# Gate product by sixteen SBUF transfers, GpSimd loads held to step events, first loads spread

## The chip, the core and the metric

The kernel runs on one core of a Trainium2 chip. The metric is the device time of one execution in microseconds. TensorE does the matrix products, VectorE (DVE) and ScalarE (ACT) everything elementwise, GpSimd (POOL) and SyncE (SP) mostly issue transfers.

## The reference

Two layers over x of 32 samples, each 128 x 512 in f32. Both add to their input.

```python
out = einsum('btc,oc->bto', x, W_base) + b_base
h = einsum('btc,erc->bter', x, As)                       # 8 experts, rank 16
x = x + out + einsum('bter,eor,be->bto', h, Bs, w) * 2.0

expert = argmax(cond_8, axis=-1)                         # one expert of 8 for each sample
up   = einsum('bsd,bhd->bsh', x, W_up[expert]) + b_up[expert]       # 512 -> 1024
gate = einsum('bsd,bhd->bsh', x, W_gate[expert]) + b_gate[expert]
x = x + einsum('bsh,bdh->bsd', silu(up) * gate, W_down[expert]) + b_down[expert]
```

## The kernel before

Every f32 product is made of three products of the parts of its operands: each operand is a high part (a ScalarE copy to `F32R`) and a low part (VectorE subtracts, line 675), and `product` (lines 897 to 901) multiplies high by high, high by low and low by high into one bank of PSUM. So each operand costs one ScalarE and one VectorE instruction ahead of its use. There are 2,880 such matrix products of 128 x 512, and nine on zeros ahead of them (`WARM`).

**First layer.** Eight groups of four samples, x laid with channels on partitions, in three buffers `xg`. For each group TensorE makes, for four blocks k of channels, the rank product `low_ps` (3 products) and the base product in four banks (12), then from the scaled `low` the last 12 products, which close the four banks: 72 in all. VectorE scales `low` by the weights of the experts, ScalarE makes `low_hi`, VectorE `low_lo`; VectorE also adds base, bias and x back into `xg` (line 739) and turns 32 x 32 blocks of it into `turned` (line 708). ScalarE stores `xg` as `x1_scratch`, SP stores `turned` as `nat_scratch` (four transfers of a quadrant, line 234) and loads the next group but two into the buffer freed. In group 0 VectorE also sorts the samples by expert (`sort_samples`) and writes a table (`make_table`) of the order, of one word for each step that says where the expert changes, and of the experts. SP waits for the table, then loads the first expert's twelve weight chunks of 512 KB (four, then two in each of groups 1 to 4) through a ring of four slots; ScalarE and VectorE split two chunks in each of groups 1 to 6 (`weights`). POOL loads the first bias after the first turn.

**Second layer.** 32 steps, one sample each, in sorted order; the experts make runs of 5, 4, 6, 6, 2, 2, 5 and 2 samples, starting at samples 0, 5, 9, 15, 21, 23, 25 and 30. For sample s TensorE runs four quarters of 12 products (up, gate, up, gate, each of 512 hidden columns; `quarter`, line 945) and then `down(s - 2)`, 24 products. ScalarE does silu, VectorE multiplies by the gate half (`gated`, line 774) into `hidden`, and turns 32 x 32 blocks into `hid_turned` (`turn_hidden`, line 783). To complete the transposition the four quadrants must be exchanged: SP stores `hid_turned` to `hid_scratch` in HBM (line 276) in step s, and in step s + 1 loads it back in four transfers, one for each quadrant, into the one buffer `hid_t` (line 285), which must wait until `hidden_low(s - 1)` has read it. In step s + 2 ScalarE and VectorE split it (`hidden_high` line 475, `hidden_low` line 791) for `down(s)`. VectorE seeds the bank of the down product with the residual `resid`, named `row` in the trace, loaded by SP in step s + 1 (`load_resid`, line 262), and the bias (`seed_down`, line 764). `turn_hidden(s, 0)` waits until the store of sample s - 1 has landed.

In VectorE's step s the order is: three middle chunks of new weights if the expert changed at s (`mid`), `seed_down(s - 2)`, `hidden_low(s - 2)`, `gated` and turn of half 0, four down chunks if it changed at s - 2 (`down`), the first two chunks if it changes at s + 1 (`ends`), x1's subtraction for s + 1, `gated` and turn of half 1, three more chunks of `ends`. Lines 827 and 837 count up semaphores where nothing is to be converted.

POOL loads the next expert's bias and first eight chunks (`UG`) once the five early ones of the current expert are split (line 374), and then the current one's four down chunks, each as its slot comes free: 7.3 MB in a row. For the second expert it waits for sample 1's x1 first.

Of the kernel before, what the change touches and what calls it, by code (L numbers as in the profile page):

```python
# [18 lines left out]
F32 = mybir.dt.float32  # L19
# [7 lines left out]
P = 128  # L27
# [23 lines left out]
WARM = 9  # L51
# [10 lines left out]
T_LEN = T_RUNS + 1  # L62


def program(nc, x_t, cond_row, cond_t, l0_w, l0_b, l1_w, l1_b, out):
    assert ER == P and S == P and G == 8 and CHUNKS == 12
    x1_dram = nc.dram_tensor("x1_scratch", (B, P, KD * S), F32, kind="Internal").ap()
    hid_dram = nc.dram_tensor("hid_scratch", (2, P, H), F32, kind="Internal").ap()
    nat_dram = nc.dram_tensor("nat_scratch", (B, NQ, QUAD, NQ, P), F32, kind="Internal").ap()

    with ExitStack() as ctx:
# [65 lines left out]
        x1_1, act_up, hidden_0, hidden_1 = over(xg_at, "early_", [D, N, N, N])  # L137
        x1, hidden = [x1_0, x1_1], [hidden_0, hidden_1]
        last_hid_t = place("last_hid_t", H, offset=xg_at)
        resid, result_0, result_1 = over(hs_at, "row_", [D, D, D])  # L140
        result = [result_0, result_1]

        hid_turned, hid_t = over(xg_at + 4 * GS * D, "late_", [H, H])
        x1_split = over(xs_at, "x1_split", [2 * D, 2 * D], F32R)
# [33 lines left out]
        hid_turn_done, hid_stored, hid_loaded = sem("hid_turn_done"), sem("hid_stored"), sem("hid_loaded")  # L178
        hid_hi_ready, hid_lo_ready = sem("hid_hi_ready"), sem("hid_lo_ready")
        resid_loaded, d_seeded, result_ready = sem("resid_loaded"), sem("d_seeded"), sem("result_ready")  # L180
        stored = [sem(f"stored{n}") for n in range(2)]
# [28 lines left out]
        def _(sp):  # L210
# [56 lines left out]
            def store(s, n):  # L267
# [3 lines left out]
                sp.dma_start(out[bass.ds(sample, 1)].rearrange("a t d -> t (a d)"), result[n][:, :]).then_inc(stored[n], 16)  # L271

            def store_turned_hidden(s, n):

                sp.wait_ge(hid_turn_done, s * 2 + 2)
                sp.dma_start(hid_dram[n], hid_turned[:, :]).then_inc(hid_stored, 16)

            def load_hidden(s, n, into, used):

                if used:  # L280
                    sp.wait_ge(hid_lo_ready, s)
                sp.wait_ge(hid_stored, s * 16 + 16)
                quads = hid_dram[n].rearrange("(i b) (j m) -> j b i m", i=NQ, j=NQ)
                for j in range(NQ):
# [743 lines left out]
```

## Time and profile before

| | us |
|---|---|
| median of 3 runs (lowest, highest) | 702.15 (701.76, 703.12) |
| the profiled execution | 703.93 |
| its span, first to last instruction | 702.2 |
| TensorE busy | 671.2 (96%), 2,889 products |
| VectorE busy | 364.6 (52%) |
| ScalarE busy | 297.9 (42%) |
| GpSimd busy | 54.0 (8%) |
| mean granted clock of TensorE | 0.985 |

Means of single instructions, as the trace has them: ScalarE copy of 128 x 512 0.63 us, of 128 x 1024 (a weight chunk, `hid_hi`) 1.06; VectorE subtraction or product of 128 x 512 0.69, of 128 x 1024 1.2; 32 x 32 transposition of 128 x 512 0.71; scale of `low` 0.69; add into `xg` 0.75. One of these on the first partition alone, 32 elements, takes 0.17.

The trace is read in this order: the granted clock, then the waits of the engine that bounds, then the timeline around each of them. A matrix product is pipelined: the trace gives it 0.39 us, while the next starts after less. Where a row ends in brackets, the engine was idle before it for so long, and what is named released it. Names are those of the tiles: `early` and `late` are the buffers laid over the first layer's x (x1 odd, act_up, hidden; hid_turned, hid_t), `row` is the residual or the result. `DVEq` is VectorE's sequencer.

### The profile page before, as it was taken

To read this page: it belongs to the slowest core of one execution; us is meant where nothing else is said; L and a number is where in the kernel's file an instruction comes from. 1 tells how busy PE (TensorE), PEld (TensorE's weight loads), DVE (VectorE), ACT (ScalarE), POOL (GpSimd) and SP (SyncE) were. 2 spreads that over 40 slices of the span, in tenths; PEclk is the share of its full clock that TensorE was granted. 3 is DMA by queue.
4 is the path that set the end of the run, shared out by engine and by line. 5 is a ranking of instruction groups with operands and counts; after the bars stand their busy time and mean duration, and the time that the engine had idled before them with its cause. 6 is when DMAs were issued, how large, how long until landed. Compare 5 with 4: busy or idle time off the path is not lost.

```text
span 702.2 us, 11431 instructions
## 1 busy us (share of the span) xinstructions
PE 671.2 (96%) x2889; PEld 547.8 (78%) x2889; DVE 364.6 (52%) x495; ACT 297.9 (42%) x432; POOL 54.0 (8%) x109
## 2 busy tenths in 40 slices
PE   8997999998899999999999999999998989999987
PEld 5875888876688878887888878888876877888865
DVE  5848676543236435634633725436547474536533
ACT  4123223313236445725434625335456573535522
POOL 0000000002000300120000300000403031100000
PEclk9998999999999999999999999999998999999999
DMA  8198788548733983397343595333888879653241
GB/s 270 61 346 264 250 254 255 143 128 308 201 141 105 346 296 119 140 373 257 111 128 111 218 364 164 105 130 109 315 297 320 306 286 333 206 207 105 91 131 48
DMA packets 78276, 146.49 MB, mean 209 GB/s; under 512 B 7090, under 2 KB 42931, under 8 KB 76339
## 3 DMA queue, kind: packets, MB, share of 16 engines
q1 hardware_dynamic: 59184, 83.12, 37.2%
q0 software_dynamic: 13888, 54.53, 21.2%
q10 hardware_dynamic: 5186, 8.67, 3.5%
q14 instruction: 15, 0.11, 0.0%
q8 instruction: 3, 0.05, 0.0%
HBM read 104.35 MB, written 41.94 MB: 208 GB/s over the span
## 4 chain that ended last, share of the span: by engine, by line
PE 60%; DMA 16%; DVE 9%; issue 6%; SPq 5%; ACT 2%; DVEq 2%; ACTq 0%
PE bank L899 20%; PE bank L900 20%; PE bank L901 20%; DMA row<-nat_scratch 11%; DVE w_lo L675 3%; DVE hid_split L795 2%; DMA xg<-x_t 2%; DMA late<-hid_scratch 2%; SPq L285 2%; SPq L234 1%; DMA hid_scratch<-late 1%; SPq L206 1%; DVE early L781 1%; DVE xg L739 1%; ACT w_hi L511 1%
## 5 line engine op out<-in xcount | busy, mean ns | idle before, releaser
L899 PE MATMUL bank<-w_hi,x_split 128*128 128x512 f32 x520 | 202.6, 390 | 3.8 <-DVE x_split L675 3.8
L901 PE MATMUL bank<-w_hi,x_split 128*128 128x512 f32 x520 | 202.3, 389 | 0.0
L900 PE MATMUL bank<-w_lo,x_split 128*128 128x512 f32 x520 | 202.3, 389 | 0.0
L463 ACT ACTIVATE bank<-bias 128x512 f32 (+1 forms) x128 | 76.4, 598 | 111.5 <-DVE early L781 98.9
L899 PEld LDWEIGHTS bank<-w_hi,x_split 128*128 128x128 f32 x520 | 97.6, 188 | 25.4 <-DVE x_split L675 3.8
L899 PE MATMUL bank<-w_hi,hid_split 128*128 128x512 f32 x248 | 100.3, 404 | 16.0 <-DVE w_lo L675 8.9
L901 PEld LDWEIGHTS bank<-w_hi,x_split 128*128 128x128 f32 x520 | 97.6, 188 | 20.3
L900 PEld LDWEIGHTS bank<-w_lo,x_split 128*128 128x128 f32 x520 | 97.6, 188 | 20.1
L900 PE MATMUL bank<-w_lo,hid_split 128*128 128x512 f32 x248 | 99.0, 399 | 0.0
L901 PE MATMUL bank<-w_hi,hid_split 128*128 128x512 f32 x248 | 98.5, 397 | 0.0
L769 DVE TENSOR_TENSOR bank<-row,bias 128x512 f32<-128x512 f32 x32 | 22.4, 700 | 127.4 <-DMA row<-nat_scratch 88.9
L479 ACT ACTIVATE hid_split<-late 128x1024 fp32r<-128x1024 f32 x31 | 32.9, 1062 | 131.0 <-PE bank L901 79.2
L781 DVE TENSOR_TENSOR early<-bank,early 128x512 f32<-128x512 f32 x64 | 43.9, 687 | 74.6 <-PE bank L901 73.5
L675 DVE TENSOR_TENSOR w_lo<-raw,w_hi 128x1024 fp32r<-128x1024 f32 x54 | 63.2, 1211 | 22.0 <-ACT w_hi L511 20.0
L899 PEld LDWEIGHTS bank<-w_hi,hid_split 128*128 128x128 f32 x248 | 47.9, 193 | 29.7 <-issue 7.3
L899 PE MATMUL bank<-x_hi,l_hi 128*128 128x512 f32 x160 | 63.1, 395 | 0.9 <-DVE x_lo L675 0.9
L900 PE MATMUL bank<-x_lo,l_hi 128*128 128x512 f32 x160 | 63.0, 394 | 0.0
L901 PE MATMUL bank<-x_hi,l_lo 128*128 128x512 f32 x160 | 62.9, 393 | 0.0
L901 PEld LDWEIGHTS bank<-w_hi,hid_split 128*128 128x128 f32 x248 | 48.1, 194 | 10.4
L493 ACT ACTIVATE early<-bank 128x512 f32<-128x512 f32 x64 | 37.8, 590 | 43.1 <-PE bank L901 43.1
L900 PEld LDWEIGHTS bank<-w_lo,hid_split 128*128 128x128 f32 x248 | 48.2, 194 | 9.8
L398 ACT ACTIVATE x_hi<-xg 128x512 fp32r<-128x512 f32 x32 | 19.9, 630 | 77.6 <-PE bank L901 60.1
(89 smaller groups left out, 599.7 us busy)
## 6 DMA issues: line engine op xcount, KB each, us to landing
raw<-l_w POOLq DMA_DIRECT2D x42, 512.0 KB, 8.6
raw_late<-l_w POOLq DMA_DIRECT2D x42, 512.0 KB, 12.3
hid_scratch<-late SPq DMA_DIRECT2D x32, 512.0 KB, 2.8
late<-hid_scratch SPq DMA_DIRECT2D x124, 128.0 KB, 2.9
nat_scratch<-turned SPq DMA_DIRECT2D x32, 256.0 KB, 4.5
bias<-l_b POOLq DMA_DIRECT2D x8, 1024.0 KB, 5.4
row<-nat_scratch SPq DMA_DIRECT2D x32, 256.0 KB, 3.0
out<-row SPq DMA_DIRECT2D x32, 256.0 KB, 2.1
```

The costliest lines, as they stand in the source:

```text
L285: sp.dma_start(into[j * QUAD:(j + 1) * QUAD, :].rearrange("b (i m) -> b i m", i=NQ), quads[j]).then_inc(hid_loaded, 16)
L398: nc.scalar.activation(xk(x_hi, k), xk(xg[n], k), ACT.Copy).then_inc(x_hi_ready, 1)
L463: nc.scalar.activation(q_ps[q][:, :], bias[:, bass.ds((run % 2) * BIAS + q * N, N)], ACT.Copy).then_inc(q_seeded, 1)
L479: nc.scalar.activation(hid_hi[:, :].rearrange("p (k i a) -> p i k a", k=KH, i=NQ), hid_t[:, :].rearrange("p (i k a) -> p i k a", k=KH, i=N ...
L493: nc.scalar.activation(act_up[:, :], q_ps[2 * half][:, :], ACT.Silu).then_inc(silu_ready, 1)
L675: return nc.vector.tensor_tensor(lo, whole, hi.bitcast(F32), ALU.subtract)
L769: nc.vector.tensor_tensor(d_ps[n][:, :].rearrange("t (k i a) -> t k i a", k=KD, i=NQ), resid[:, :].rearrange("t (i k a) -> t k i a", k=KD, ...
L781: nc.vector.tensor_tensor(hidden[half][:, :], q_ps[2 * half + 1][:, :], act_up[:, :], ALU.mult).then_inc(h_ready, 1)
L795: nc.vector.tensor_tensor(hid_lo[:, :].rearrange(by_quad, k=KH, i=NQ), hid_t[:, :].rearrange("p (i k a) -> p i k a", k=KH, i=NQ), hid_hi[: ...
L899: nc.tensor.matmul(dst, still_hi, moving_hi, start=first and not onto, stop=False, skip_group_check=onto)
L900: nc.tensor.matmul(dst, still_hi, moving_lo, start=False, stop=False, skip_group_check=onto)
L901: return nc.tensor.matmul(dst, still_lo, moving_hi, start=False, stop=last, skip_group_check=onto)
```

## The change

1. **The exchange.** `hid_scratch` is gone. In step s, after the second turn, SP moves the sixteen 32 x 256 blocks of `hid_turned` straight into `hid_t`, which is now two buffers, even and odd (`exchange`). A step has no hidden load ahead of its other transfers. `turn_hidden(s, 0)` waits until the sixteen of sample s - 1 have landed (`hid_moved`).
2. **Buffers.** `hidden` and `result` are one buffer each instead of two. x1's split for even samples lies over `xg`'s first buffer, no more over `x_hi` and `x_lo`, so for sample 0 it is made on ScalarE as soon as group 6 is stored and turned, and on VectorE ahead of the last group's adds.
3. **GpSimd.** The table has a row `T_START`, four operations more on VectorE, with the sample at which each run starts. The loads of the next expert's bias and chunks wait until the sample ahead of the current run has been exchanged, and the down chunks until the run's first sample has. For the second expert five chunks go ahead of the bias, and three wait for sample 0's exchange. The first bias waits for group 2's turn.
4. **First loads.** The first expert's chunks are two in each of groups 0 to 5, behind that group's store and x load. ScalarE issues sample 1's x1 load, after its first silu.
5. **Rank product first.** From group 1 on all four rank products precede the base products, and ScalarE and VectorE make `low`'s parts after the first block of the next x instead of after the third.
6. Eleven products on zeros, not nine.

```diff
-WARM = 9
+WARM = 11
@@ SyncE, first layer
-            for c in range(FIRST_RING):
-                load_chunk(first, c)
             for g in range(G):
                 store_turned(g)
                 if g + XB < G:
                     load_x(g + XB, g % XB, g // XB + 1)
-                for c in range(2 * g + 2, 2 * g + 4):
-                    if FIRST_RING <= c < CHUNKS:
+                for c in range(2 * g, min(2 * g + 2, CHUNKS)):
+                    if c >= FIRST_RING:
                         wait_converted(c - FIRST_RING)
-                        load_chunk(first, c)
+                    load_chunk(first, c)
@@ SyncE, steps
-            def store_turned_hidden(s, n):
+            def exchange(s, n, used):
+                if used:
+                    sp.wait_ge(hid_lo_ready, s - 1)
                 sp.wait_ge(hid_turn_done, s * 2 + 2)
-                sp.dma_start(hid_dram[n], hid_turned[:, :]).then_inc(hid_stored, 16)
-            def load_hidden(s, n, into, used):
-                if used:
-                    sp.wait_ge(hid_lo_ready, s)
-                sp.wait_ge(hid_stored, s * 16 + 16)
-                quads = hid_dram[n].rearrange("(i b) (j m) -> j b i m", i=NQ, j=NQ)
-                for j in range(NQ):
-                    sp.dma_start(into[j * QUAD:(j + 1) * QUAD, :].rearrange("b (i m) -> b i m", i=NQ), quads[j]).then_inc(hid_loaded, 16)
+                for i in range(NQ):
+                    for j in range(NQ):
+                        sp.dma_start(hid_t[n][j * QUAD:(j + 1) * QUAD, i * QUAD * KH:(i + 1) * QUAD * KH],
+                                     hid_turned[i * QUAD:(i + 1) * QUAD, j * QUAD * KH:(j + 1) * QUAD * KH]).then_inc(hid_moved, 16)
@@ SyncE, def step
-                if start != 0:
-                    load_hidden(s - 1, 1 - n, hid_t, start != 1)
...
-                store_turned_hidden(s, n)
+                exchange(s, n, start is None or start >= 2)
@@ GpSimd
-            pool.wait_ge(turn_done, GS)
+            pool.wait_ge(turn_done, 3 * GS)
...
                 pool.wait_ge(raw_early_free, EARLY)
-                pool.wait_ge(raw_mid_free, MID)
...
+                for c in range(EARLY):
+                    load_chunk(expert, c)
                 load_bias(expert, BIAS)
-                for c in range(UG):
+                pool.wait_ge(raw_mid_free, MID)
+                pool.wait_ge(hid_moved, 16 * NQ * NQ)
+                for c in range(EARLY, UG):
                     load_chunk(expert, c)
...
+                    start = pool.value_load(table[0:1, bass.ds(r + T_START, 1)], min_val=1, max_val=B)
                     with pool.If(runs > r + 1):
                         expert = entry(pool, T_EXPERT, r + 1, E - 1)
-                        wait_converted(EARLY - 1, r)
+                        pool.wait_ge(hid_moved, start * 16 * NQ * NQ)
...
                     expert = entry(pool, T_EXPERT, r, E - 1)
+                    pool.wait_ge(hid_moved, start * 16 * NQ * NQ + 16 * NQ * NQ)
                     for c in range(UG, CHUNKS):
@@ ScalarE, def step, and ahead of the steps
                 silu(s, 0, start != 0)
+                if start == 0:
+                    for m, stores in enumerate((3, 4, 2)):
+                        act.wait_ge(x1_stored[m], 16 * stores)
+                    sample = entry(act, T_SAMPLE, 1, B - 1)
+                    act.dma_start(x1[1][:, :], x1_dram[bass.ds(sample, 1)].rearrange("a p n -> p (a n)")).then_inc(x1_loaded[1], 16)
...
             low_high(G - 1)
+            act.wait_ge(x1_stored[0], 16 * 3)
+            act.wait_ge(turn_done, (G - 1) * GS)
+            x1_high(0, 0, used=False)
             act.wait_ge(x1_made, (G - 1) * KD + 1)
             seed(0, 3, 0)
-            act.wait_ge(x_used, G * KD)
-            x1_high(0, 0, used=False)
@@ VectorE, def group and def turn_hidden
+                else:
+                    x1_low(0, 0)
                 for m in range(KD):
-                    if last and m == 1:
-                        x1_low(0, 0)
...
-                if half == 0:
-                    dve.wait_ge(hid_stored, s * 16)
+                if half == 0 and not first:
+                    dve.wait_ge(hid_moved, s * 16 * NQ * NQ)
```

What moves, as the program's order shows it. SyncE at the end of the first layer's group 0: `raw` is a weight chunk, `xg` a group of x. Before, the last of the four chunks and on:

```order
L220 DMA raw<-l_w 128x1024
L234 DMA nat_scratch<-turned 32x16x128 x4
L228 DMA xg_60<-x_t 128x2048
L234 DMA nat_scratch<-turned 32x16x128 x4
L228 DMA xg_61<-x_t 128x2048
L220 ISA
L220 DMA raw<-l_w 128x1024
```

After, from the load of the table's entry on:

```order
L207 ISA x2
L235 DMA nat_scratch<-turned 32x16x128 x4
L229 DMA xg_60<-x_t 128x2048
L221 ISA
L221 DMA raw<-l_w 128x1024
L221 ISA
L221 DMA raw<-l_w 128x1024
L235 DMA nat_scratch<-turned 32x16x128 x4
L229 DMA xg_61<-x_t 128x2048
```

The four chunks ahead of group 3's x (`xg_60`) are gone, and two stand behind it.

SyncE in the loop of steps, the end of an even step and the beginning of the odd one. `row` is residual or result, `late` the turned hidden and `hid_t`. Before:

```order
L264 DMA row_82<-nat_scratch 128x512
L275 ISA
L276 DMA hid_scratch<-late_85 128x1024
L206 ISA
L206 TENSOR_LOAD table
L206 ISA x2
L271 ISA
L271 DMA out<-row_83 128x512
L282 ISA
L285 DMA late_86<-hid_scratch 32x4x256 x4
```

After:

```order
L263 DMA row_80<-nat_scratch 128x512
L276 ISA
L279 DMA late_84<-late_83 32x256 x16
L207 ISA
L207 TENSOR_LOAD table
L207 ISA x2
L270 ISA
L270 DMA out<-row_81 128x512
```

Sixteen transfers stand where one store stood, and the four loads of the next step are gone.

## Rows read from the trace of the kernel before

**Rows 1.** Waits of TensorE: us in total, times, longest.

```profile
PE bank L899 <- DVE w_lo L675: 8.9, 3, 4.0
...
PE bank L899 <- DVE low_lo L675: 5.5, 2, 4.7
...
PE bank L899 <- DVEq L837: 3.4, 4, 1.1
...
PE bank L899 <- DVEq L827: 1.2, 1, 1.2
```

**Rows 2.** Timeline of TensorE: start, duration, count; in brackets idle before, releaser.

```profile
10.44 0.40 PE L899 MATMUL bank<-x_hi,l_hi 128*128 128x512 f32 x1
10.67 0.40 PE L900 MATMUL bank<-x_lo,l_hi 128*128 128x512 f32 x1
...
60.63 0.80 PE L899 MATMUL bank<-low_hi,l_hi 128*128 128x512 f32 x1 [4.69 <-DVE low_lo L675]
...
65.50 0.40 PE L899 MATMUL bank<-x_hi,l_hi 128*128 128x512 f32 x1
...
148.02 0.50 PE L899 MATMUL bank<-w_hi,x_split 128*128 128x512 f32 x1 [0.71 <-DVE x_split L675]
...
161.41 0.50 PE L899 MATMUL bank<-w_hi,x_split 128*128 128x512 f32 x1 [2.22 <-DVE x_split L675]
...
173.44 0.49 PE L899 MATMUL bank<-w_hi,x_split 128*128 128x512 f32 x1 [0.86 <-DVE x_split L675]
...
187.12 0.49 PE L899 MATMUL bank<-w_hi,hid_split 128*128 128x512 f32 x1 [2.50 <-DVE hid_split L795]
...
194.29 0.39 PE L899 MATMUL bank<-w_hi,x_split 128*128 128x512 f32 x1
...
255.38 0.50 PE L899 MATMUL bank<-w_hi,hid_split 128*128 128x512 f32 x1 [1.09 <-DVEq L837]
...
540.33 0.80 PE L899 MATMUL bank<-w_hi,hid_split 128*128 128x512 f32 x1 [3.02 <-DVE w_lo L675]
```

**Rows 3.** Stretches: length, busy of five engines, granted clock, DMA share, GB/s.

```profile
60.00:66.00 6.00, 5.37 (x15) 4.25 (x16) 3.73 (x6) 2.27 (x3) 0.00 (x0) 0.58 0.96 322
...
160.00:180.00 20.00, 17.73 (x77) 14.36 (x78) 6.08 (x9) 6.99 (x12) 4.75 (x9) 1.00 0.95 328
```

**Rows 4.** Chain that ended last: start, us, what.

```profile
43.95 12.10 DMA xg<-x_t
...
163.21 8.61 DMA hid_scratch<-late
...
239.65 12.52 DMA row<-nat_scratch
```

**Rows 5.** Timeline of VectorE.

```profile
32.05 0.41 DVE L666 TENSOR_TENSOR wide<-wide,sort_rows 1x256 f32<-1x256 f32 x1
...
33.59 2.47 DVE L708 STREAM_TRANSPOSE turned<-xg 128x512 f32<-128x512 f32 x4
...
38.54 0.69 DVE L675 TENSOR_TENSOR low_lo<-low,low_hi 128x512 fp32r<-128x512 f32 x1
...
147.88 2.06 DVE L739 SCALAR_TENSOR_TENSOR xg<-bank,base_b,xg 128x512 f32<-128x512 f32 x3
...
159.10 0.71 DVE L788 STREAM_TRANSPOSE late<-early 128x512 f32<-128x512 f32 x1 [4.56 <-DMA nat_scratch<-turned]
...
252.53 0.70 DVE L769 TENSOR_TENSOR bank<-row,bias 128x512 f32<-128x512 f32 x1 [12.71 <-DMA row<-nat_scratch]
```

**Rows 6.** Timeline of SyncE's queue.

```profile
171.84 1.75 SPq L285 DMA_DIRECT2D late<-hid_scratch  x4
```

**Rows 7.** Timeline of GpSimd.

```profile
161.37 3.46 POOL L334 DMA_DIRECT2D raw<-l_w  x6
...
227.59 0.53 POOL L340 DMA_DIRECT2D bias<-l_b  x1 [61.60 <-DVEq L695]
```

**Rows 8.** DMA issues of the page: count, KB each, median us to landing.

```profile
late<-hid_scratch SPq DMA_DIRECT2D x124, 128.0 KB, 2.9
```

More of the change, by code:

```diff
@@ L134, in program @@
         assert at[0] <= nc.sbuf_usable_end, (at[0], nc.sbuf_usable_end)
[L137 to L144, printed above, removed]
+        x1_split_0, = over(xg_at, "x1_split_even", [2 * D], F32R)
+        x1_1, act_up = over(xg_at + 4 * 2 * D, "early_", [D, N])
+        resid, result, hidden = over(hs_at, "row_", [D, D, N])
+        hid_turned, hid_t_0 = over(xg_at + 4 * GS * D, "late_", [H, H])
+        x1_split_1, = over(xs_at, "x1_split_odd", [2 * D], F32R)
+        hid_t_1, = over(xs_at + 4 * 2 * D, "hid_t_odd", [H])
+        hid_t = [hid_t_0, hid_t_1]
+        x1, x1_split = [x1_0, x1_1], [x1_split_0, x1_split_1]
         hid_hi, hid_lo = over(xs_at + 4 * 4 * D, "hid_split", [H, H], F32R)
@@ L426, in group @@
             def group(g, n, loaded, weights=None):
-                for k in range(KD - 1):
+                for k in range(KD):
                     if k == 0:
@@ L714, in group @@
                     sort_samples()
-                elif not last:
-                    for k in range(KD - 2):
-                        x_low(g + 1, (n + 1) % XB, k)
                 dve.wait_ge(low_done, g + 1)
@@ L731, in group @@
                 if not last:
-                    for k in range(0 if first else KD - 1, KD):
+                    for k in range(0 if first else 1, KD):
                         x_low(g + 1, (n + 1) % XB, k)
+                else:
+                    x1_low(0, 0)
                 for m in range(KD):
-                    if last and m == 1:
-                        x1_low(0, 0)
                     dve.wait_ge(base_done, g * KD + (m + 1))
@@ L860, in step @@
                     dve.wait_ge(nat_stored, 16 * NQ * G)
-                turn_hidden(s, 0)
+                turn_hidden(s, n, 0, start == 0)
                 switch(word, s, down=() if start is not None and start < 3 else range(UG, CHUNKS), ends=() if last else range(0, 2), before=before)
@@ L865, in step @@
                 gated(s, 1, start == 0)
[L866 removed]
+                turn_hidden(s, n, 1)
                 if not last:
@@ L903, in group, with low_part @@
             def group(g, n, first=False):
+                def low_part(k):
+                    a = slice(k * L0C, k * L0C + ER)
+                    got = product(low_ps[:, :].rearrange("p (s t) -> p s t", s=GS), l0_hi[:, a], l0_lo[:, a],
+                                  xk(x_hi, k), xk(x_lo, k), k == 0, k == KD - 1)
+                    if k == KD - 1:
+                        got.then_inc(low_done, 1)
+                if not first:
+                    pe.wait_ge(low_scaled, g)
+                    for k in range(KD):
+                        pe.wait_ge(x_lo_ready, g * KD + (k + 1))
+                        low_part(k)
                 for k in range(KD):
@@ L907, in group @@
                         pe.wait_ge(l0_lo_ready, k + 1)
[L908 to L916 removed]
+                        pe.wait_ge(x_lo_ready, k + 1)
+                        low_part(k)
                     for m in range(KD):
```

89 lines of the change are left out of this document (40 added, 49 removed).

## The prediction

> **What bounds the kernel now.** I read the granted clock first, then who waits for whom on TensorE, then TensorE's timeline around each wait, and only then the other engines there. TensorE is the bound: 2,880 matrix products at one every 0.227 us (starts at 10.44 and 10.67) [rows 2] are 653 us. The span is 702.2, so 49 us can be argued about. What is not start and tail is waits, and the low clock behind some of them. A bracket in [rows 2] is idle time; as a product lasts 0.39 but the next starts after 0.227, a wait costs its bracket plus 0.16. Where the next stage's first row is shown, the low clock is read too: 12 products from 60.63 to 65.50 took 4.87 and not 2.72, so 2.15 more, with a granted clock of 0.58 there [rows 3]; 24 from 187.12 to 194.29 took 7.17 and not 5.44, 1.73 more.
>
> The waits, by place:
> - group 2, before the rank products at 60.63: 4.69 + 0.16, and 2.15 of low clock: **7.0**;
> - group 1, the second of the two `low_lo` waits [rows 1]: 5.5 − 4.7 = 0.8, some 1.0 with its 0.16;
> - start of sample 0, 1 and 2 (148.02, 161.41, 173.44): 0.9, 2.4, 1.0; before the first down product (187.12): 2.7 + 1.7. Together **8.7**;
> - four waits for DVEq L837 and one for L827 [rows 1], all at the down products one step behind a change of expert (255.38 is the first): 3.4 + 1.2 + 5 × 0.16, and about 0.1 each of slow restart: **5.9**;
> - three waits for `w_lo` [rows 1], 8.9 us, one at 540.33 [rows 2]: down weights converted late, the last after sample 29's products.
>
> **First loads and group 2.** Group 3's x load is issued at 43.95 and takes 12.10 [rows 4], to 56.05; ScalarE stands in front of it and has `low_high(2)` behind it. Ahead of it in SP's queue are 2 MB of weights, and beside it 1.3 MB of biases from POOL. After the change the queue has first the natural store, then this load, then two chunks; the biases wait for group 2's turn. I count: turn 0 ends at 33.59 + 2.47 = 36.1 [rows 5]; the table grows by four operations, two of 256 elements at 0.41 as L666 [rows 5] and two small ones, 1.3 us with gaps, so 37.4. Then 1 MB store and 1 MB x at 0.33 MB/us [rows 3] (2 us to start) are in by 46 to 48, and two chunks by 50. ScalarE converts them (two at 1.0; durations of single instructions are in the table of the profile), VectorE follows (1.2), then 0.7 scale, 0.6 `low_hi`, 0.7 `low_lo`: 54 to 54.5. TensorE wants it at 55.7. So the wait goes, with 1 us in hand. What it costs elsewhere: `store_x1(1)` stands behind the two conversions on ScalarE and leaves near 51, not 43; group 4's x follows by 61, against 64 when it is wanted. Three or four groups run late by falling amounts, none by more than they have.
>
> Group 1 does not gain. The rank product goes first, but VectorE is in the table and turn until 37.4; then scale 0.7, one x subtraction, `low_lo`: 39.4. Before, it ended at 38.54 + 0.69 = 39.2 [rows 5]. Two more warm-up products may bring the clock up sooner in group 0, but the sort on VectorE ends just before the first rank product is scaled, so this is taken away there and again by the table; zero, between 0 and 0.5. Sum of the front: 7.0 − 0.1 = **6.9**.
>
> **Samples 0 to 2.** With x1 split for sample 0 ahead of the last group's adds, and in a place of its own, 0.9 goes. The adds then run 1.6 earlier (the three at 147.88 stand behind that subtraction [rows 5]), and so the natural store, for which VectorE waits until 159.10 [rows 5]: 157.4. Turn 0.7, x1 subtraction 0.7: sample 1 starts at 158.9, with a wait of 0.9 where 158.0 was wanted. ScalarE's own issue of sample 1's x1 is in by 155 and is not last.
>
> Sample 2 is where it is given back. `turn_hidden(1, 0)` waits for the move of sample 0. Before, that was one store of 0.5 MB, issued at 163.21 and landed 8.61 later [rows 4], among POOL's burst (a bias, then chunks from 161.37, six in 3.46 us [rows 7]). By its issue some 2.8 MB stood ahead; at 0.33 MB/us [rows 3] this is how long they take. The same holds for 256 KB of `row` at 239.65: 12.52, until the burst of 227.59 was over [rows 4, 7]. So in a burst a transfer of SP lands when about what was issued ahead of it has moved. Now POOL starts at 158.2 with five chunks and a bias, 3.7 MB; the sixteen transfers start at 160.3, one each 0.44 (four of L285 took 1.75 [rows 6]), end at 167.3, and everything, 4.7 MB, is in at 172 to 173. Sample 2 then starts near 173.6, 3.8 behind its due time, with some 1.9 of low clock, as after 2.50 at 187.12. But the down product of sample 0 has all it needs, and its 4.4 are gone. Sample 3 starts at 191.9 where it was 194.3 (both with the same end of group 7). Sum: **2.3**, between 0 and 8.7.
>
> The page "DMA: Bandwidth & Descriptors" of the Trainium skill, section "Queues, rings and completion order", says that a DMA engine goes round between the queues that have work, a packet from each. By that the store at 163.21 should have had half of the rate and landed in about 5 us; the trace has 8.61, so the measurement speaks for my count, and the rule remains as a rival below.
>
> **Steady steps.** Count from the end of a sample's four quarters. Hidden is turned at +1.5, sixteen issues end at +8.6, the last lands 2.9 later as the quadrant loads did [rows 8]: +11.5. VectorE asks for it at 5.4 + 5.4 + 0.9 = +11.8, just behind. If late it delays the next turn, the x1 subtraction and the second product, and TensorE stands only if the move ends later than about +20. SP has 7.0 + 3 × 0.4 to issue in a step of 16.3. So zero, while an issue stays under (20.3 − 1.5 − 2.9)/16 = 1.0.
>
> **Changes of expert.** The row at 252.53 tells the wait: VectorE stood 12.71 for `row` [rows 5], whose load was issued behind the hidden loads and behind 7.3 MB of POOL. Now POOL starts when the move of the sample before has landed, +12 instead of +6, and after eight chunks waits again. SP issues `row` at about +13, since it no longer has the hidden load's wait in front; 2 to 3 MB are ahead, it lands near +20 to +22, and is wanted at +24 and tolerated to +29. All five go: **5.9**, between 3 and 5.9. Of the cover: the down chunks come last, at +38; in the runs of two samples they are wanted at +43. The three `w_lo` waits stay: the one at 540.33 is three middle and then four down chunks on VectorE in one step; nothing of it is moved.
>
> **Rivals.**
> (a) The round of the queues holds for the sixteen transfers: the first move lands by 169, sample 2 waits 1, no low clock. 5 more, 682.
> (b) `row` still lands with the end of the burst, or group 2's chunks come 3 us later than I count: half of either term is lost: 691 to 696. For it: one late transfer at 239.65 took 12.52.
> (c) The sixteen issues slow down. Each is its own descriptor job, and in a burst a full ring could hold SP. Beyond 1.0 us each (2.3 times the row's 0.44) the move ends after +20, and each of 30 steps is longer by the excess: at 1.1 us 16 × 0.1 = 1.6 per step, 48 in all, 48 − 15: 735. The mechanism turns the result at about 1.03. Against it: 0.44 in the row, and the same number of 1 KB pieces as before. The same page (section "Anatomy of one DMA") gives a fixed cost of about 2 us for each DMA; were that serial, 32 us would exceed a step. The quadrant loads of [rows 6, 8], issued 0.44 apart and landed 2.9 after, overlap, so here it is a latency.
> (d) POOL's new waits bind: the chunks come late for the two-sample runs (wanted at +43, in at +38) and two waits of 5 us appear: 692 to 697 with the rest won; with (b) too, no change.
>
> **How the numbers follow.** 6.9 + 2.3 + 5.9 = 15.1. The profiled execution has 703.93 (span 702.2 and 1.7 around it): 688.8. The median of the three runs is 1.8 below it: **687.0**. Chances: this 0.60 (684 to 691), (a) 0.15, (b) and (d) 0.15, no change 0.03, (c) 0.07. The range leaves out (c), no change and the ends of the others: 681 to 695. Faster by over 0.2% 0.90, within 0.2% (what a measurement can tell) 0.03, slower 0.07.
>
> **What would show it.** Right: no `low_lo` wait over 2 us; a new wait of 3 to 5 at sample 2, ended by x1's subtraction after the first move; the first down product without a wait; no L837 or L827 waits of 1 us; the `w_lo` waits as before. Wrong: SP's issues over 1 us; the turn of hidden ahead of every second product waiting; a longer `w_lo` wait near 535; rank products of group 2 still late.

## The result, and the profile after

| | before | after |
|---|---|---|
| median of 4 runs (lowest, highest), us | 702.12 (701.76, 703.12) | 717.39 (717.03, 718.51) |
| ratio (95% interval) | | 1.0218 (1.02 to 1.0236) |
| profiled execution, and its span | 703.93, 702.2 | 717.59, 715.9 |

The forecast was 687.0 with a range of 681 to 695; the changed kernel is 15.3 us slower than before. It was to be 15.1 faster, so 30 us have to be found. Lines moved: the subtraction (675) is now 682, the turn of hidden (788) 791, the counts (837, 827) 840 and 830, the sixteen transfers are line 279, POOL's chunks 324 and bias 330 and 334.

TensorE's waits after, in total, times, longest, for [rows 1]:

```profile
PE bank L899 <- DVE w_lo L682: 10.1, 3, 4.8
PE bank L899 <- DVE x_split_even L682: 7.1, 1, 7.1
PE bank L899 <- DVEq L840: 3.1, 5, 1.5
PE bank L899 <- DVEq L830: 2.2, 3, 1.3
PE bank L899 <- DVE x_lo L682: 1.9, 1, 1.9
...
PE bank L899 <- DVE low_lo L682: 1.2, 2, 0.9
PE bank L899 <- DVE x_split_odd L682: 0.3, 1, 0.3
```

`low_lo` has shrunk from 5.5 to 1.2 and `w_lo` is much as it was. The waits on the counts, which were to go, stand: eight with 5.3 us where five had 4.6. One wait for x1's split takes 7.1. All idle stretches from the first product on are together 27.6 us where they were 28.95, counted as the prediction counts them: each bracket with its 0.16 and about 0.1 of slow restart. The low clock's cost beyond that is 9.6 where it was 10.0. So waits do not make the kernel slower; they only failed to get shorter.

What made it slower is in the products that wait for nothing. TensorE's timeline in the second layer, start and duration, after:

```profile
143.22 0.40 PE L900 MATMUL bank<-w_lo,x_split_even 128*128 128x512 f32 x1
143.46 0.40 PE L901 MATMUL bank<-w_hi,x_split_even 128*128 128x512 f32 x1
143.69 0.40 PE L899 MATMUL bank<-w_hi,x_split_even 128*128 128x512 f32 x1
...
145.56 0.40 PE L901 MATMUL bank<-w_hi,x_split_even 128*128 128x512 f32 x1
```

and before:

```profile
199.95 0.39 PE L900 MATMUL bank<-w_lo,x_split 128*128 128x512 f32 x1
200.18 0.39 PE L901 MATMUL bank<-w_hi,x_split 128*128 128x512 f32 x1
200.41 0.39 PE L899 MATMUL bank<-w_hi,x_split 128*128 128x512 f32 x1
...
202.22 0.39 PE L901 MATMUL bank<-w_hi,x_split 128*128 128x512 f32 x1
```

The first and the last of each fence are ten products apart: 2.34 us after and 2.27 before. Averaged over the trace the interval is 0.2333 and 0.2267 us. In the first layer of the changed kernel the interval is still 0.227. The granted clock is the same; the windows (length, five engines, clock, DMA share, GB/s) after and before:

```profile
143.00:146.00 3.00, 3.00 (x14) 2.43 (x13) 2.14 (x4) 0.60 (x1) 0.00 (x0) 1.00 0.75 252
```

```profile
200.00:203.00 3.00, 3.00 (x15) 2.49 (x14) 1.91 (x3) 0.95 (x2) 0.00 (x0) 1.00 0.66 193
```

The second layer has 2,304 products, and 2,304 × 0.0067 = 15.4 us; added up over the intervals of the trace it is 15.0 (before 0.4). With the first product 1.0 us later (7.45, not 6.48) and 1.8 less of waits and low clock, 14.6 + 1.0 − 1.8 = 13.8 is the whole difference of the spans, 13.7. The 1.0 is no effect of the change that is shown: the first product starts between 6.4 and 7.7 us in the traces of all the kernels here, in those of the kernel before with nothing changed but the places too.

Now the step that the prediction called steady. This is SyncE's queue after, for [rows 6]:

```profile
154.56 11.17 SPq L279 DMA_DIRECT2D late<-late  x16
...
172.99 10.11 SPq L279 DMA_DIRECT2D hid_t_odd<-late  x16
...
236.91 10.19 SPq L279 DMA_DIRECT2D hid_t_odd<-late  x16
```

Sixteen issues take 10.1 to 11.2 us, 0.63 to 0.70 each, not 7.0. The page's issues (count, KB each, median us to landing), for [rows 8]:

```profile
late<-late SPq DMA_DIRECT2D x256, 32.0 KB, 1.9
hid_t_odd<-late SPq DMA_DIRECT2D x256, 32.0 KB, 1.9
```

The chain after, for [rows 4]: start, us, what. In a burst of POOL the last piece of a move takes 5 to 6 us, otherwise 1.8:

```profile
165.13 5.11 DMA late<-late
...
246.51 6.00 DMA hid_t_odd<-late
...
264.78 1.83 DMA late<-late
```

VectorE after, for [rows 5]:

```profile
170.33 0.71 DVE L791 STREAM_TRANSPOSE late<-row 128x512 f32<-128x512 f32 x1 [10.51 <-DMA late<-late]
...
252.53 0.71 DVE L791 STREAM_TRANSPOSE late<-row 128x512 f32<-128x512 f32 x1 [5.17 <-DMA hid_t_odd<-late]
...
323.51 0.71 DVE L791 STREAM_TRANSPOSE late<-row 128x512 f32<-128x512 f32 x1 [5.88 <-DMA hid_t_odd<-late]
```

and TensorE, for [rows 2]:

```profile
57.14 0.50 PE L899 MATMUL bank<-low_hi,l_hi 128*128 128x512 f32 x1 [0.34 <-DVE low_lo L682]
...
171.84 0.79 PE L899 MATMUL bank<-w_hi,x_split_even 128*128 128x512 f32 x1 [7.15 <-DVE x_split_even L682]
...
252.81 0.50 PE L899 MATMUL bank<-w_hi,hid_split 128*128 128x512 f32 x1 [0.77 <-DVEq L840]
...
323.79 0.50 PE L899 MATMUL bank<-w_hi,hid_split 128*128 128x512 f32 x1 [1.47 <-DVEq L840]
...
547.09 0.62 PE L899 MATMUL bank<-w_hi,hid_split 128*128 128x512 f32 x1 [2.64 <-DVE w_lo L682]
...
698.73 0.76 PE L899 MATMUL bank<-w_hi,hid_split 128*128 128x512 f32 x1 [4.81 <-DVE w_lo L682]
```

The last wait for `w_lo`, which is 698.73 here, was in the kernel before:

```profile
686.22 0.75 PE L899 MATMUL bank<-w_hi,hid_split 128*128 128x512 f32 x1 [3.99 <-DVE w_lo L675]
```

At 252.81 and 323.79 TensorE starts a down product 0.3 us after VectorE's turn starts: the turn had stood 5.17 and 5.88 us for the move of the sample before, and behind it in VectorE's program is the `switch` that counts `down_ready` up (L840), for which TensorE waits. Seven of the eight waits for a count look like this, behind a turn that stood 4.3 to 5.9 us for a move; ahead of the eighth, at 305.25, the turn had not stood, and VectorE came late from three chunks of new weights. VectorE's page line has both: 712 ns a turn, and 79.1 us of idle time ahead of the 64, 53.6 of it for moves into the odd tile:

```profile
L791 DVE STREAM_TRANSPOSE late<-row 128x512 f32<-128x512 f32 x64 | 45.6, 712 | 79.1 <-DMA hid_t_odd<-late 53.6
```

### The profile page after: what moved, and what is told of

The parts are those of the page before. It is cut to its first block, busy times and chain, and to the rows that moved or that the text cites. A ratio compares the mean times of both kernels' runs of the same rounds, so it can differ in the third digit from the quotient of the medians.

```text
span 715.9 us, 11808 instructions
## 1 busy us (share of the span) xinstructions
PE 685.3 (96%) x2891; PEld 547.3 (76%) x2891; DVE 365.0 (51%) x499; ACT 300.0 (42%) x432; POOL 54.3 (8%) x109
## 4 chain that ended last, share of the span: by engine, by line
PE 43%; SPq 18%; DVE 12%; DMA 12%; issue 11%; DVEq 3%; ACT 1%; POOLq 0%; POOL 0%; ACTq 0%
SPq L279 16%; PE bank L899 15%; PE bank L901 14%; PE bank L900 14%; DMA hid_t_odd<-late 5%; DVE w_lo L682 4%; DMA bias<-l_b 3%; DVE row L784 2%; DVE late L791 1%; DMA late<-late 1%; DMA raw<-l_w 1%; DVE hid_split L798 1%; DVE xg L742 1%; DMA nat_scratch<-turned 1%; SPq L235 1%
## 5 line engine op out<-in xcount | busy, mean ns | idle before, releaser
L899 PE MATMUL bank<-w_hi,hid_split 128*128 128x512 f32 x248 | 101.7, 410 | 15.4 <-DVE w_lo L682 10.1
L899 PE MATMUL bank<-w_hi,x_split_even 128*128 128x512 f32 x264 | 105.3, 399 | 7.1 <-DVE x_split_even L682 7.1
L900 PE MATMUL bank<-w_lo,x_split_even 128*128 128x512 f32 x264 | 105.0, 398 | 0.0
L901 PE MATMUL bank<-w_hi,x_split_odd 128*128 128x512 f32 x264 | 104.4, 396 | 0.0
L901 PE MATMUL bank<-w_hi,x_split_even 128*128 128x512 f32 x256 | 101.7, 397 | 0.0
L899 PE MATMUL bank<-w_hi,x_split_odd 128*128 128x512 f32 x256 | 101.3, 396 | 0.3 <-DVE x_split_odd L682 0.3
L900 PE MATMUL bank<-w_lo,x_split_odd 128*128 128x512 f32 x256 | 101.2, 395 | 0.0
L791 DVE STREAM_TRANSPOSE late<-row 128x512 f32<-128x512 f32 x64 | 45.6, 712 | 79.1 <-DMA hid_t_odd<-late 53.6
L784 DVE TENSOR_TENSOR row<-bank,early 128x512 f32<-128x512 f32 x64 | 44.0, 687 | 67.7 <-PE bank L901 67.7
L899 PEld LDWEIGHTS bank<-w_hi,hid_split 128*128 128x128 f32 x248 | 48.0, 194 | 31.8 <-DVE w_lo L682 6.2
L899 PEld LDWEIGHTS bank<-w_hi,x_split_even 128*128 128x128 f32 x264 | 50.0, 189 | 19.7 <-issue 7.6
L900 PEld LDWEIGHTS bank<-w_lo,x_split_even 128*128 128x128 f32 x264 | 50.0, 190 | 12.0
L901 PEld LDWEIGHTS bank<-w_hi,x_split_odd 128*128 128x128 f32 x264 | 49.6, 188 | 12.0
```

Source lines behind the costliest of these rows:

```text
L784: nc.vector.tensor_tensor(hidden[:, :], q_ps[2 * half + 1][:, :], act_up[:, :], ALU.mult).then_inc(h_ready, 1)
L791: nc.vector.transpose(hid_turned[:, :].rearrange("p (j k a) -> p k j a", j=NQ, k=KH)[:, half * KD:(half + 1) * KD], hidden[:, :].rearrange ...
L899: nc.tensor.matmul(dst, still_hi, moving_hi, start=first and not onto, stop=False, skip_group_check=onto)
L900: nc.tensor.matmul(dst, still_hi, moving_lo, start=False, stop=False, skip_group_check=onto)
L901: return nc.tensor.matmul(dst, still_lo, moving_hi, start=False, stop=last, skip_group_check=onto)
```

## The experiments

The kernels ran on three chips (e1 to e8 on one, e9 to e12 on the second, e13 to e16 on the third). Each ratio is to the kernel before on the same chip, with a 95% interval; it can differ by some 0.2% from the quotient of the two medians. Where two kernels of different chips are compared, the ratios count.

**The place of the operands.** The table of before has 73 words, 292 bytes, and is laid in 320; the row `T_START` makes it 324, laid in 352. Everything placed behind it, the splits of x1 and of hidden among it, moved by 32 bytes against `w_hi` and `w_lo`, which lie ahead of it. In the kernel before, the distance from `w_hi` to the splits is 186,880 = 365 × 512 bytes. The changed kernel has its even split of x1 at a new place, over `xg`, and that too is 32 bytes more than a multiple of 512 away. So each kernel here makes the table longer and changes nothing else: by 8 words (32 bytes) as below, and by 16, 32, 64 and 128 words in the others.

```diff
-T_LEN = T_RUNS + 1
+T_LEN = T_RUNS + 1 + 8
```

> The kernel before with eight unused entries behind the table (32 bytes); everything placed behind the table in SBUF (x1, the first layer's weights, x, the splits of x1 and of hidden) lies 32 bytes further, the weight splits w_hi and w_lo ahead of it stay. Address theory: the changed kernel's slower products in the second layer (one each 0.2333 us, not 0.2267) come from this shift alone, so this kernel has 0.2333 there too: 2304 x 0.0067 = 15.4 us more, some 717. Rival (the sixteen transfers, or the new places of the buffers, slow the products): unchanged, 702.

> The kernel before with sixteen unused entries behind the table, a shift of 64 bytes. If it is the alignment to 64 bytes that counts: 0.2267 us a product and 702. If any shift counts (a conflict of particular addresses): more than 0.2267, up to 717.

> The kernel before with 32 unused entries behind the table: what lies behind it moves by 128 bytes, where 32 and 64 both gave 0.2333 us a product in the second layer. Alignment theory (the stationary operand of the second layer, the splits of x1 and of hidden, must lie on 128 bytes, or at the same place within 128 bytes as the weights it is multiplied with): 0.2267 and 702. Rival (an address beyond which it is slow, or any other place than the old one): 0.2333, 711 to 713.

> The kernel before with 64 unused entries, a shift of 256 bytes. If the place within 256 bytes counts: 0.2267 us a product, 702 to 703. If it is 512: 0.2333 or between, 705 to 707.

> The kernel before with 128 unused entries behind the table: a shift of 512 bytes for all behind it, against the weight splits that stay. In the kernel before the splits of x1 and of hidden lie a multiple of 512 bytes behind w_hi; shifts of 32, 64 and 128 gave the slower products, a shift of everything by 32 did not. If the place within 512 bytes of the one operand against the other counts: 0.2267 us a product, 702. If only the old distance is fast, whatever the multiple: 0.2333, 707 to 712.

And one in which the weights move with the splits:

```diff
-        at = [(nc.sbuf_base + 31) // 32 * 32]
+        at = [(nc.sbuf_base + 31) // 32 * 32 + 32]
```

> The kernel before with every buffer 32 bytes further, the weight splits too. If the place of one operand against the other within 128 bytes counts, this is as before: 0.2267 us a product in both layers, 702. If each operand must itself lie on 128 bytes: 0.2333 in the second layer, 711, and the first layer (whose operands were both moved by 32 in the earlier kernel and stayed at 0.2267) tells nothing new.

| kernel before, splits moved by | us | ratio | interval of second-layer products |
|---|---|---|---|
| 32 | 711.65 | 1.0128 (1.0095 to 1.0161) | 0.2333 |
| 64 | 713.21 | 1.0132 (1.0101 to 1.0164) | 0.2333 |
| 128 | 707.05 | 1.0075 (1.0053 to 1.0096) | 0.2333, later 0.2324 |
| 256 | 704.12 | 1.0007 (0.9985 to 1.0029) | 0.2267 |
| 512 | 703.32 | 0.9995 (0.9976 to 1.0014) | 0.2267 |
| 32, weights too | 703.18 | 1.0016 (1.0005 to 1.0028) | 0.2267 |

TensorE's timeline with 32 bytes, the first and the last again ten products apart, 2.34 us:

```profile
200.00 0.40 PE L900 MATMUL bank<-w_lo,x_split 128*128 128x512 f32 x1
200.23 0.40 PE L901 MATMUL bank<-w_hi,x_split 128*128 128x512 f32 x1
...
202.34 0.40 PE L901 MATMUL bank<-w_hi,hid_split 128*128 128x512 f32 x1
```

So the interval hangs on the place of the splits relative to the weights: 0.2267 where their distance has moved by 0, 256 or 512 bytes, and longer for 32, 64 and 128. Other distances were not tried. It isn't the length of the table, nor, as far as one shift of everything by 32 bytes shows, the absolute place. Why it is so, and why 128 is a little better, was not found. The price in this kernel is 9 to 11 us and not 15: waits shrink when TensorE asks later (25.5 us of idle time with 32 bytes, 28.95 before), and in that trace the low clock behind them costs some 6 us less, 2 of these at the first products, where executions differ anyhow.

**The same in the changed kernel.**

> The changed kernel with eight unused entries more behind the table, so that what lies behind it is shifted by 64 bytes against the kernel before, not by 32. Address theory: 0.2267 us a product in the second layer, 717.4 - 15.4 = 702. Rival (transfers or the new buffers): 0.2333 stays, 717.

> The changed kernel with 24 unused entries more, so that what lies behind the table is moved by 128 bytes against the kernel before. Alignment theory: 0.2267 us a product in both layers; of the 15.1 us of slower products some are cover for the waits behind the exchange, as in the kernel before moved by 32 bytes, where 9 to 11 us came out: 704 to 708, with longer waits at the changes of expert and, if the exchange cannot end within a step of 16.3, waits elsewhere. Rival: 717.

> The changed kernel with a shift of 512 bytes instead of 32. By the same rule 0.2267 us a product in the second layer, 15 us less work for TensorE; but the sixteen transfers then fill more of the shorter step, and waits behind them grow: 702 to 708. If the rule is wrong: 717.

With 64, 128 and 512 bytes instead of 32: 717.56, 715.0 and 715.05 us (ratios 1.0214, 1.019, 1.016; the last 1.0119 to 1.02). The idea of e3, that a multiple of 64 would do, fell, and so did that of e5 and e7, that 128 would. With 512 the interval is back at 0.2267, 14 us of TensorE's time, but the kernel wins only 2.3 by the medians and 4 by the ratios, where 9 to 15 were expected. Its waits tell why:

```profile
PE bank L899 <- DVE w_lo L682: 12.6, 3, 6.5
PE bank L899 <- DVEq L840: 8.1, 6, 2.0
PE bank L899 <- DVE x_split_even L682: 7.6, 1, 7.6
PE bank L899 <- DVEq L830: 4.7, 3, 1.9
```

Idle time grew from 27.6 to 41.3 us, 7.5 of it at the counts (12.8 after 5.3). The slow products had only covered a second limit. The kernels e11, e12, e14 and e15 are made from e10, where the first is out of the way.

**The count ahead of the turn.** VectorE's `switch`, which counts `down_ready` up, goes ahead of `turn_hidden(s, n, 0)`; all sixteen transfers stay. Where the expert changes, the same `switch` holds the conversion of the four down chunks and of the first two chunks of new weights, and these move ahead of the turn with the count.

```diff
-                turn_hidden(s, n, 0, start == 0)
                 switch(word, s, down=..., ends=..., before=before)
+                turn_hidden(s, n, 0, start == 0)
```

> As the one before, with VectorE's branch that counts up down_ready (and converts down and first chunks) ahead of the turn of half 0 instead of behind it. Theory: the waits of 0.3 to 1.6 us at the down products after a change of expert come from this turn, which waits for the sixteen transfers, while TensorE waits only for the count behind it. They go: 4 to 7 us less. Rival (TensorE waits for the residual or for hidden's low part): unchanged.

696.16 us, 0.9872 (0.9832 to 0.9911): 19 less than e10, where 4 to 7 were expected, and faster than before. Both rows of the counts are gone; idle time is 25.9, 15.4 less. So most of the gain is the nine waits for a count (12.8 us, and 0.3 for each with its restart). VectorE's turn still stands for the move in e11, and TensorE has no wait there:

```profile
318.49 0.71 DVE L791 STREAM_TRANSPOSE late<-row 128x512 f32<-128x512 f32 x1 [6.59 <-DMA hid_t_odd<-late]
```

The chain of the page (shares of the span) changes hands, e10 and then e11:

```profile
SPq L279 20%; PE bank L899 8%; PE bank L900 8%; PE bank L901 8%; DVE w_lo L682 6%; DMA hid_t_odd<-late 5%; DMA raw<-l_w 3%; DVE row L784 3%; DMA x_scratch<-xg 3%; DMA bias<-l_b 2%; DVE late L791 2%; DMA late<-late 2%; DVE hid_split L798 1%; DVEq L207 1%; DMA l_raw<-l_w 1%
```

```profile
PE bank L899 20%; PE bank L900 20%; PE bank L901 20%; SPq L279 6%; DMA raw<-l_w 3%; DMA x_scratch<-xg 3%; DVE w_lo L682 3%; DMA bias<-l_b 2%; DMA hid_t_odd<-late 2%; DVE row L784 1%; DMA l_raw<-l_w 1%; DVE late L791 1%; DVE xg L742 1%; DMA nat_scratch<-turned 1%; SPq L235 1%
```

SyncE's issues no longer carry a fifth of the chain; TensorE's products stand in front.

**Four transfers for sixteen.** The bytes and the waits are the same, but each quadrant is copied as one transfer onto itself; the exchange between quadrants is left out.

```diff
                 for i in range(NQ):
-                    for j in range(NQ):
-                        sp.dma_start(hid_t[n][j * QUAD:..., i * QUAD * KH:...], hid_turned[i * QUAD:..., j * QUAD * KH:...])
+                    sp.dma_start(hid_t[n][i * QUAD:(i + 1) * QUAD, :], hid_turned[i * QUAD:(i + 1) * QUAD, :])
```

> As the changed kernel with the shift of 512 bytes, but hidden moves in four transfers of 128 KB, each quadrant to itself: the same bytes and buffers, the exchange between quadrants left out. Theory: what holds the exchange is the issue of sixteen transfers on SyncE, 0.63 us each, 10 us of a step of 16.3. With four the move ends 8 us earlier: the 7 us wait at sample 2 and the waits at the down products go, and GpSimd's loads start earlier: 10 to 14 us less than with sixteen, 688 to 694. Rival (the move between two places of SBUF, or GpSimd's waits, cost the time): within 3 us of it.

681.57 us, 0.9692 (0.965 to 0.9735), 33.5 less than e10, where 10 to 14 were expected, with the turn's wait and the order of VectorE as they were. SyncE:

```profile
311.14 2.44 SPq L278 DMA_DIRECT2D late<-late  x4
...
329.75 2.43 SPq L278 DMA_DIRECT2D hid_t_odd<-late  x4
```

2.4 us for four issues, 0.61 each: here a transfer has its price, not a byte. The wait at sample 2 is 3.0 (7.6 in e10), the waits on counts are gone, and those for `w_lo` are 4.8 (12.6 in e10); POOL's loads, which wait for the moves, start earlier there. So how the move is cut is the cause in sample 2 and at the changes of expert alike. Fewer transfers also mean longer pieces, 4 KB of a partition and not 1 KB; e15 below loads in pieces of 1 KB, has five transfers in all and is fast too, so the number is the likelier reason.

**Both together, and what is left.** e13 has the count first at the changed kernel's own places (32 bytes). e14 is e11 without POOL's new wait ahead of the down chunks. e4 is e3 with POOL's first five chunks held until sample 0 has moved.

> The changed kernel at its own places (shift of 32 bytes) with VectorE's count of down_ready ahead of the turn of half 0. With the splits a multiple of 512 bytes away this gave 696.2. If the slower products (2304 x 0.0066 = 15.2 us) cost in full once the waits behind the exchange are gone: 709 to 711. If other waits still cover them, as in the changed kernel itself, where the 512 bytes gave back only 2.3: 698 to 701.

> Shift of 512 bytes and the count ahead of the turn (696.2), without GpSimd's wait for the first sample's exchange ahead of the four down chunks. Theory: this wait makes the down bias of the last run land late, and the wait before down product 30 (5.1 + 0.3 and 2.4 of low clock) falls to 4.15 as before, the one at down product 25 (2.3) and 23 shrink: 692 to 695. Rival: the chunks now stand ahead of the residual and the exchange in bursts, and waits at the changes of expert come back: 696 or more.

> As the one before, and GpSimd's first five chunks for the second expert also wait until sample 0's sixteen transfers have landed. Theory: the 7.3 us wait at sample 2 is the exchange held up by these chunks; without them it ends after its own issue, 16 x 0.63 = 10 us plus 2, near 167 instead of 170, and about 3 us of the wait and its low clock go: 697 to 699. Rival (the sixteen issues alone take this long): the wait stays over 5 us, same time as the one before.

- e13: 701.4 us, 0.9994 (0.997 to 1.0018). So there are four corners: 1.0218 as changed, 1.016 with the places mended, 0.9994 with the order mended, 0.9872 with both. The order gives 16 or 20 us, the places 4 or 9 (by the medians 16 or 19, and 2.3 or 5.2): the two causes cover one another. At the changed kernel's places the order is worth more than its counts: their waits were 5.3 us of the 16. The `w_lo` waits fell from 10.1 to 6.2, with less low clock behind them, now that conversions stand ahead of the turn too; how much of it is theirs was not separated. Its two waits for `w_lo` ahead of the last are, where the kernel as changed had 2.64 and 2.66:

```profile
572.25 0.50 PE L899 MATMUL bank<-w_hi,hid_split 128*128 128x512 f32 x1 [0.80 <-DVE w_lo L682]
...
607.16 0.50 PE L899 MATMUL bank<-w_hi,hid_split 128*128 128x512 f32 x1 [0.69 <-DVE w_lo L682]
```

- e14: 694.98 us, 0.9887 (0.9854 to 0.9919). The wait at the last run falls to 4.0 (4.9 in e11), but samples 25, 27 and 28 now begin after waits of 1.0 to 1.2 each. The medians put it 1 us ahead of e11, the ratios 1 us behind: no net worth of POOL's wait is shown.
- e4: 718.05 us, 1.0218, where 697 to 699 were expected. Sample 2 waits 3.62 (7.04 in e3), but the second move now falls in the burst, VectorE stands longer for it (9.41, 3.65 in e3), and sample 3 and a down product wait in turn. TensorE's and VectorE's rows of e4:

```profile
167.40 0.79 PE L899 MATMUL bank<-w_hi,x_split_even 128*128 128x512 f32 x1 [3.62 <-DVE x_split_even L682]
...
187.61 0.49 PE L899 MATMUL bank<-w_hi,x_split_odd 128*128 128x512 f32 x1 [0.46 <-DVE x_split_odd L682]
```

```profile
165.89 0.71 DVE L791 STREAM_TRANSPOSE late<-row 128x512 f32<-128x512 f32 x1 [6.97 <-DMA late<-late]
...
186.09 0.71 DVE L791 STREAM_TRANSPOSE late<-row 128x512 f32<-128x512 f32 x1 [9.41 <-DMA hid_t_odd<-late]
```

**The first layer alone.** The kernel before, with the first chunks spread, the first bias held to group 2's turn and the rank product first; the second layer and all places untouched.

```diff
-            for c in range(FIRST_RING):
-                load_chunk(first, c)
...
-            pool.wait_ge(turn_done, GS)
+            pool.wait_ge(turn_done, 3 * GS)
...
-                    if k == 0 and not first:
-                        pe.wait_ge(low_scaled, g)
...
+                if not first:
+                    pe.wait_ge(low_scaled, g)
+                    for k in range(KD):
+                        pe.wait_ge(x_lo_ready, g * KD + (k + 1))
+                        low_part(k)
```

> The kernel before (table, exchange and buffers as they were) with the first layer's part of the change alone: chunks two in each group behind the x load, first bias behind group 2's turn, rank product first. Theory: the wait of 4.7 us in group 2 and its low clock go (7 us) and nothing comes in their place: 695 to 696. Rival (the later store of group 1's x1 and the chunks come late for the second layer): 699 or more.

694.03 us, 0.9906 (0.9871 to 0.994). Group 2's wait, TensorE's timeline:

```profile
54.35 0.50 PE L893 MATMUL bank<-low_hi,l_hi 128*128 128x512 f32 x1 [0.46 <-DVE low_lo L673]
```

0.46 instead of 4.69, and the gain is 7.8 us by the medians, 6.6 by the ratio: the front's term.

**Over HBM, with two tiles.** The kernel of e10 with the move of before: one store and then four loads, but in the same step and into the two tiles, and the next turn waits for the store alone.

```diff
+                sp.dma_start(hid_dram[n], hid_turned[:, :]).then_inc(hid_stored, 16)
                 if used:
                     sp.wait_ge(hid_lo_ready, s - 1)
-                ... sixteen transfers
+                sp.wait_ge(hid_stored, s * 16 + 16)
+                quads = hid_dram[n].rearrange("(i b) (j m) -> j b i m", i=NQ, j=NQ)
+                for j in range(NQ):
+                    sp.dma_start(hid_t[n][j * QUAD:(j + 1) * QUAD, :].rearrange("b (i m) -> b i m", i=NQ), quads[j]).then_inc(hid_moved, 16)
@@ VectorE, turn_hidden
-                    dve.wait_ge(hid_moved, s * 16 * NQ * NQ)
+                    dve.wait_ge(hid_stored, s * 16)
```

> The changed kernel with the shift of 512 bytes, and the exchange again over HBM, one store and four loads, both issued in the same step into the two turned tiles; the next turn waits for the store alone. Theory: it is the number of transfers, so this is near the kernel with four transfers (681.6) and differs by what the burst adds to store and load: 682 to 688. Rival (SP standing for the store, 3 us in each step, or HBM traffic costs): 692 or more.

686.56 us, 0.9765 (0.9735 to 0.9796). Its store and loads on SyncE:

```profile
308.82 0.33 SPq L276 DMA_DIRECT2D hid_scratch<-late  x1
317.36 1.84 SPq L282 DMA_DIRECT2D late<-hid_scratch  x4
...
329.53 0.33 SPq L276 DMA_DIRECT2D hid_scratch<-late  x1
332.15 1.75 SPq L282 DMA_DIRECT2D hid_t_odd<-hid_scratch  x4
```

0.33 us of issue for the store and 1.8 for the loads, against 10.1. A detour over HBM of twice the bytes beats the direct move of sixteen pieces by 28 us at the same places; part of it is that the next turn waits only for the store. Against e11, where that wait no longer reaches TensorE's counts, it is 8 to 10 us. No row of TensorE waits for a count; 12.1 us for `w_lo` are most of what is left. Of all that keep the reference's computation this one is the fastest, and beats both kernels.

## Why the prediction was wrong, point by point

**What bounds the kernel: failed in one number.** "TensorE is the bound: 2,880 matrix products at one every 0.227 us" was taken for fixed. The interval hung on where the splits lay, and the edit that moved them, eight words on a table, was costed as 1.3 us on VectorE. It took 14.6 us of TensorE's time, on no line of the sum. As the waits of the next points covered part of it, its price alone was 4 us here, and 9 where the order was mended.

**Front, 6.9: right.** Group 2's wait is 0.34 (57.14) instead of 4.69. Group 1's `low_lo` began at 39.39 and ended at 40.1 against a forecast 39.4. The end of group 7 came 5.55 us sooner, though the first product was 1.0 later. e8 alone gained 7.8, or 6.6 by its ratio. Group 1 did not gain, as forecast.

**Samples 0 to 2, 2.3: the mechanism right, the size not.** Sample 0 has no wait, sample 1 0.28; the first down product has none. At sample 2 the wait was to be 3.8, ended by x1's subtraction behind the first move. That is what ended it, but it took 7.15; the low clock behind it was 1.6, with 1.9 forecast. The mis-sized term is the issue of the sixteen transfers, "one each 0.44": they took 0.70 in the burst, 11.2 us. The last then took 5.1 us to land (165.13). From the last product of group 7 to the first of sample 3 it is 48.9 us where it was 47.4; 1.1 of that are the slower products, so the term came to −0.4 and not to 2.3.

**Steady steps: the limit of +20 failed, and this is the step that cost most.** "TensorE stands only if the move ends later than about +20" overlooked an order in VectorE's program. `turn_hidden(s, 0)` waits for the move, and the count of `down_ready` stands behind it. TensorE's next down product asks for that count before it asks for anything the turn makes: 72 products after the end of the four quarters, at +16.8 with an interval of 0.2333 and at +16.3 with 0.2267. With issues of 0.63, a move begun at +1.5 has its last piece issued at +11.6, and landed at +13 at rest, but +17 in a burst. So the term itself, 0, held at rest, and failed in POOL's bursts, which come at the changes of expert. e11 moves the count, and the conversions with it, and gains 19 us; e12 shortens the issue and gains 33.5.

**Changes of expert, 5.9: failed by the same step.** `row` is indeed no longer late there. But where five waits on the counts were to go, eight stand, since the move, late in POOL's burst, holds the turn. The term of 5.9 came to about −1.5: with their 0.16 and restart the eight take 7.4 us. The page of the Trainium skill "DMA: Bandwidth & Descriptors", section "Anatomy of one DMA", has, for transfers that GpSimd issues, a fixed cost of about 2 us for each DMA. The landings of these transfers of SyncE, 1.8 to 1.9 us after their issue begins, agree with it. The landings overlap, as the prediction said; what does not is the issue, 0.63 to 0.70 us of SyncE each, one after the other (154.56 and 172.99).

**`w_lo` waits stay: nearly right.** 10.1 where 8.9 stood. The one at 540.33 with 3.02 is now at 547.09 with 2.64; the last is 4.81 (698.73) where it was 3.99 (686.22), for the down chunks and then the down bias of the last run came later, rival (d) in small: without POOL's new wait it is 4.0 again (e14).

**Rival (c)** had the right culprit, slow issues, with a point of decision (1.0 us each) drawn from the wrong limit of +20; at 0.63 they already cost. Rival (a) did not come true: the last piece took 5 to 6 us to land in a burst, behind SyncE's issue, and sample 2 waited 7.15 and not 1. So the count of what is ahead, not half of the rate for each queue, was nearer; how the queues share in a burst was not tested by itself.

**Still open:** what in the chip makes the interval depend on the distance; and what would cure the `w_lo` waits, which every kernel here has.

## What to carry to other kernels

Where a wait is put on an instruction, list everything behind it on that engine, semaphore counts above all: a count that costs nothing held TensorE for 12.8 us in e10, because it stood behind a wait for a move. Moved ahead of it, together with the conversions of weights beside it, it gave back 16 to 20 us. Cost a transfer by its issue and count the issues: sixteen of 32 KB took 10 us of SyncE, four of 128 KB 2.4. And after any edit that changes the size of a buffer, compare the interval of two products that wait for nothing before reading anything else.

## What the runs showed of the hardware that was not expected

The interval of two products of 128 x 512 (`F32R` operands) at the full granted clock depends on the distance in SBUF of their two operands: 0.2267 us where the distance was a multiple of 512 bytes or 256 off it, 0.2333 where it was 32 or 64 off, 0.2324 to 0.2333 at 128. The Trainium skill, "SBUF — State Buffer", section "Operand start alignment", says that an operand must start at a multiple of its element size. All of these do, and the time of a product still differs by 3%.

The issue of a transfer from SBUF to SBUF of 32 partitions took SyncE 0.61 to 0.63 us whether of 32 KB (e10) or 128 KB (e12), where a load from HBM of 128 KB took 0.44 ([rows 6]) to 0.46 (1.84 for four in e15).
